# A third PSUM bank for the attention output, and inverses written over the row sums

### What does this kernel compute?

```python
h = x + attn(layernorm(x)) @ Wo      # q, k with rotary embedding; softmax(q k^T / sqrt(128)), causal
out = h + lora_experts(layernorm(h))
```

### Which lines change?

Three output banks (4, 5, 7) are used in turn in the first seven stages, two (4, 5) in the last. Bank 7 is also the bank of V's transposes, so two waits are added between these users. There are three `esum`, and `rcp` of a tile is written over the `esum` of that tile; Ln no longer waits for the output of the tile before, and the first sum of a tile waits for the output of three tiles before.

```diff
-    esum = [at(f"esum{i}", 512, F32R, ES + 2048 * i) for i in range(2)]
+    esum = [at(f"esum{i}", 512, F32R, ES + 2048 * i) for i in range(3)]
-    rcp = at("rcp", 512, F32, RC)
+    rcp = [at(f"rcp{i}", 512, F32, ES + 2048 * i) for i in range(3)]
...
+    def obank_no(t):
+
+        return (4, 5, 7)[t % NT % 3] if t < 7 * NT else 4 + t % 2
+
+    def obank_of(t):
+        return bank[obank_no(t)]
+
+    def obank_before(t):
+
+        return max([x for x in range(max(0, t - NT), t) if obank_no(x) == obank_no(t)], default=-1)
...
-            if i == 0 and t >= 2:
-                e.wait_ge(s_ao, t - 1)
+            if i == 0 and obank_before(t) >= 0:
+                e.wait_ge(s_ao, obank_before(t) + 1)
+            if i == 0 and tp == 2 and t < 7 * NT:
+                e.wait_ge(s_ve, 4 * k + 4)
...
-            nc.tensor.matmul(obank[t % 2], vt[:, i * 128:(i + 1) * 128], ering[step % 4][:, :],
+            nc.tensor.matmul(obank_of(t), vt[:, i * 128:(i + 1) * 128], ering[step % 4][:, :],
...
+            if k and c == "V" and g == 0:
+                e.wait_ge(s_ao, k * NT)
...
-            if t:
-                e.wait_ge(s_ao, t)
-            nc.scalar.activation(rcp[:, :], nbank, AF.Ln).then_inc(s_ln, 1)
+            nc.scalar.activation(rcp[t % 3][:, :], nbank, AF.Ln).then_inc(s_ln, 1)
             e.wait_ge(s_ln, t + 1)
-            nc.scalar.activation(rcp[:, :], rcp[:, :], AF.Exp, scale=-1.0).then_inc(s_rcp, 1)
+            nc.scalar.activation(rcp[t % 3][:, :], rcp[t % 3][:, :], AF.Exp, scale=-1.0).then_inc(s_rcp, 1)
...
-            if i <= 1 and t >= 2:
-                e.wait_ge(s_n, t - 1)
+            if i <= 1 and t >= 3:
+                e.wait_ge(s_ao, t - 2)
...
-            nc.vector.tensor_tensor(qtile(k, g, jl), heads4(obank[t % 2]), heads4(rcp[:, :]),
+            nc.vector.tensor_tensor(qtile(k, g, jl), heads4(obank_of(t)), heads4(rcp[t % 3][:, :]),
```

More of the change, by code:

```diff
@@ L314, in row_sums @@
                 e.wait_ge(s_ln, t)
-            nc.tensor.matmul(nbank, onesr[:, :], esum[t % 2][:, :],
+            nc.tensor.matmul(nbank, onesr[:, :], esum[t % 3][:, :],
                              start=True, stop=True).then_inc(s_n, 1)
@@ L731, in accumulate @@
                 return
-            if i <= 1 and t >= 2:
-                e.wait_ge(s_n, t - 1)
+            if i <= 1 and t >= 3:
+                e.wait_ge(s_ao, t - 2)
             if i == 0:
-                nc.vector.tensor_copy(esum[t % 2][:, :], er[:, :]).then_inc(s_es, 1)
+                nc.vector.tensor_copy(esum[t % 3][:, :], er[:, :]).then_inc(s_es, 1)
             elif i == 1:
-                nc.vector.tensor_tensor(esum[t % 2][:, :], ering[(step - 1) % 4][:, :], er[:, :],
+                nc.vector.tensor_tensor(esum[t % 3][:, :], ering[(step - 1) % 4][:, :], er[:, :],
                                         OP.add).then_inc(s_es, 1)
@@ L740, in accumulate @@
                 e.wait_ge(s_es, adds_at(step) - 1)
-                nc.vector.tensor_tensor(esum[t % 2][:, :], esumf[t % 2], er[:, :],
+                nc.vector.tensor_tensor(esum[t % 3][:, :], esumf[t % 3], er[:, :],
                                         OP.add).then_inc(s_es, 1)
```

### Where does the old version spend its time?

One profiled execution on the slowest core, in us unless ns is written; L12 is line 12 of the kernel. 1 busy time (PEld: TensorE's weight loads), 2 busy tenths in 40 slices (PEclk: granted clock), 3 DMA queues, 4 the chain that ended last, 5 costly groups with the idle time before them and its releaser, 6 DMA issues.

```text
span 3122.3 us, 45393 instructions; the slowest of 8 cores (3116.2 to 3122.3 us)
## 1 busy us (share of the span) xinstructions
PE 2886.8 (92%) x13289; PEld 1306.9 (42%) x13556; DVE 1552.2 (50%) x2529; ACT 1223.6 (39%) x1701; POOL 328.8 (11%) x450
## 2 busy tenths in 40 slices
PE   1669899999999989989989989999999999999997
PEld 1334344444444434434434434444444444444442
DVE  3643477377377367367467457545534213213314
ACT  3650265266266266266266356355520000001000
POOL 0000011110100101101100000001111111111110
PEclk9879999999999999999999999999999999999997
DMA  7522243643634724544553221253448657756754
GB/s 223 196 78 41 34 58 46 84 50 51 83 47 57 80 49 62 69 60 62 61 68 52 35 38 35 51 204 135 143 161 267 230 184 250 233 184 200 243 185 152
DMA packets 109459, 354.36 MB, mean 113 GB/s; under 512 B 12456, under 2 KB 12456, under 8 KB 90024
## 3 DMA queue, kind: packets, MB, share of 16 engines
q1 hardware_dynamic: 62856, 266.45, 24.7%
q0 software_dynamic: 46368, 85.00, 23.0%
HBM read 388.14 MB, written 81.79 MB: 151 GB/s over the span
## 4 chain that ended last, share of the span: by engine, by line
PE 85%; DVE 5%; issue 4%; ACT 3%; DMA 2%; DVEq 0%; ACTq 0%; SPq 0%; POOLq 0%
PE bank L436 40%; PE bank L467 28%; PE bank L293 7%; PE bank L307 7%; DMA tri_sb<-tri 1%; ACT e L554 1%; PE bank L364 1%; DVE bst L668 1%; ACT xsn L515 1%; PE bank L372 1%; PE bank L315 1%; DVE t L704 1%; DVE t L702 1%; DVE q L749 1%; DVE t L701 1%
## 5 line engine op out<-in xcount | busy, mean ns | idle before, releaser
L436 PE MATMUL bank<-xnT,wb 128*128 128x512 bf16 x6035 | 1503.0, 383 | 31.6 <-ACT xnT L526 19.7
L554 ACT ACTIVATE e<-bank,small 128x512 bf16<-128x512 f32 x1088 | 841.6, 776 | 605.6 <-PE bank L293 475.3
L436 PEld LDWEIGHTS bank<-xnT,wb 128*128 128x128 bf16 x6144 | 605.0, 99 | 736.5 <-issue 52.3
L467 PE MATMUL bank<-aoT,wo 128*128 128x512 bf16 x3504 | 839.1, 379 | 4.4 <-issue 0.9
L741 DVE TENSOR_TENSOR esum<-esum,e 128x512 fp32r<-128x512 f32 x840 | 580.8, 691 | 306.1 <-ACT e L554 254.1
L467 PEld LDWEIGHTS bank<-aoT,wo 128*128 128x128 bf16 x3584 | 344.8, 98 | 417.5 <-issue 17.0
L307 PE MATMUL bank<-e,vt 128*128 128x512 bf16 x1021 | 390.8, 383 | 72.8 <-DVE q L749 41.5
L293 PE MATMUL bank<-q,kt 128*128 128x512 bf16 x1088 | 415.7, 382 | 3.3 <-DVE q L717 2.3
L583 ACT ACTIVATE sq<-d 128x512 f32<-128x512 bf16 x124 | 77.8, 627 | 670.4 <-DVE d L788 670.4
L1010 POOL DMA_DIRECT2D wb<-wqkv x192 | 102.3, 534 | 1844.0 <-PE bank L436 1803.9
L762 DVE TENSOR_TENSOR h<-bank,h 128x512 f32<-128x512 f32 x128 | 88.0, 688 | 398.6 <-PE bank L467 392.3
(11 more groups left out here) (81 smaller groups left out, 1171.8 us busy)
## 6 DMA issues: line engine op xcount, KB each, us to landing
wo<-wos SPq DMA_DIRECT2D x128, 1024.0 KB, 4.9
wb<-wqkv POOLq DMA_DIRECT2D x192, 256.0 KB, 9.4
xs<-x SPq DMA_DIRECT2D x16, 2048.0 KB, 9.3
wos<-wo POOLq DMA_DIRECT2D x128, 256.0 KB, 12.9
h<-xt SPq DMA_DIRECT2D x128, 256.0 KB, 5.0
out<-h SPq DMA_DIRECT2D x128, 256.0 KB, 7.4
aod<-q SPq DMA_DIRECT2D x28, 512.0 KB, 2.6
aoT<-aod SPq DMA_DIRECT2D x4, 3584.0 KB, 17.2
```

What stands on the lines that cost most here:

```text
L436: m = nc.tensor.matmul(pbank[n % 2], wblk[blk_slot(b)][:, (ci % 8) * 128:(ci % 8 + 1) * 128], xchunk(g, ci), start=(ci == 0), stop=(ci == ...
L467: m = nc.tensor.matmul(pbank[u % 2], wob[u % NW][:, ci * 128:(ci + 1) * 128], src, start=(ci == 0), stop=(ci == NCH - 1))
L554: nc.scalar.activation(ering[step % 4][:, :], sbank[step % 2], AF.Exp, bias=cvals[:, 3:4], scale=cvals[:, 2:3]).then_inc(s_ex, 1)
```

### How long did it take before?

| | |
|---|---|
| time, median of 3 runs | 3127.68 us (3125.71 to 3127.91) |
| the profiled execution's own time | 3123.85 us |
| its span | 3122.3 us (cores 3116.2 to 3122.3) |
| TensorE matmul busy | 2886.8 us, 92% |
| VectorE busy | 1552.2 us, 50% |
| ScalarE busy | 1223.6 us, 39% |
| GpSimd busy | 328.8 us, 11% |
| chain that ended last | TensorE 85%, VectorE 5%, issue 4%, ScalarE 3%, DMA 2% |
| granted TensorE clock, mean of the core | 0.978 |

### What happened to the run time?

Change in run time: -1.1%.

The changed kernel takes 3092.61 us (median) against 3126.69 us for the kernel before: 34.1 us less, a ratio of 0.9889 with a 95% interval of 0.9871 to 0.9907. The profiled execution took 3092.42 us; its span is 3090.9 us on the slowest core, 3084.2 to 3090.9 us over the eight. In some executions one die ran at a visibly lower clock and took longer: the ratios leave these out, while the medians count them, which moves no median by more than 1.3 us.

What follows compares the result with a forecast made beforehand. TensorE, busy 92% of the span, was taken as the bound, so only its idle time could be won. 4.0 us a stage in seven stages gave 28 us, less 3 us: 3103 us, range 3093 to 3115.

Steps and rivals of the forecast that it cites:

- the fifth tile's wait of 2.58 us: At a stage's start, TensorE's second wait, for a later normalised output: forecast to go altogether, winning 2.58 us a stage.
- the third tile's wait of 2.54 us: At a stage's start, TensorE's wait for its output bank: forecast to go, with some 1.6 us of mask wait following.
- The sum for a stage: Start of each of seven stages: 2.54 + 2.58 + 0.8 (a wait for an exponential) - 1.6 - 0.3 is 4.0 us won.
- The 0.3 us set aside for row sums that wait for Ln: At a stage's start, row sums would wait for ScalarE's Ln: 0.3 us a stage subtracted from the gain.
- the clock, which the prediction put at nothing: TensorE's clock had no term in the forecast, which said only TensorE's idle time can be won.
- the 3 us taken off: Over the whole kernel, a denser stage leaves VectorE less slack and more mask waits: 3 us off the 28 us gain.
- the 28 us of the forecast before its deduction: Gain of 4.0 us a stage at the starts of seven of eight stages, before 3 us were taken off.
- The way to slower: VectorE falls behind at every rotary block; mask waits grow from 27.3 to 75 us, about 3135 us; slower by over 0.2%: 0.03.

### Why was the prediction right in direction and too small?

The forecast was 3103 us, 24 us faster, with a range of 3093 to 3115 us; measured were 3092.61 us, 34.1 us faster and just beyond the fast end of the range. The main cause of the gain is that TensorE no longer waits, at the start of seven of the eight stages, for an output bank that VectorE has yet to read. The recorded idle time ahead of the product with V went from 72.8 to 43.7 us, 29.1 us. When one of these waits alone, that of the fifth tile, was put back into the changed kernel, the time went to 3123.8 us. The rest of the gain, 4 to 6.5 us, is time that TensorE no longer spends at half its clock; this part the prediction did not have.

Point by point:

- **Where the waits go.** It was forecast that the fifth tile's wait of 2.58 us goes altogether, and that the third tile's wait of 2.54 us shrinks to some 1.6 us, because the next tick needs the mask behind the same rotary block. Both were right: the fifth tile's wait is gone, the third tile's became 1.67 us in every one of the seven stages. With the third tile's wait put back alone, the waits grew by 0.98 us a stage and not by 2.6 us.
- **The sum for a stage.** 4.0 us were forecast; the distance from a stage's first product with V to that of its fifth tile went from 20.06 to 15.89 us, 4.17 us in the second stage of the slowest core. Seven such stages make 29.2 us. The last stage, which was counted as nothing, reaches its fifth tile no earlier on any core. The 0.3 us set aside for row sums that wait for Ln did not show as a wait.
- **The step that failed most: the clock, which the prediction put at nothing.** It said that only TensorE's idle time can be won, and priced a wait at its length. But the granted clock falls to half (0.50, the lower of its two levels) at idle time of TensorE, and each fall costs 1.7 us. Before the change 16.4 us to a core went that way, after it 12.4 us, so 4 us of the gain are clock. That the idle time is the cause was shown on the fifth tile's wait: put back empty it cost 31.2 us, 18.2 us of them the wait and 12.8 us the clock (25.2 us lost); with ten extra matmuls in the wait, the product starting hardly earlier, the time fell from 3123.8 to 3102.8 us and the loss to 6.2 us. The Trainium skill, page "TensorE: Matmul & The Clock Gate", section "What's actually happening", describes a gate that sets this clock by how busy TensorE has recently been, with 1.2 and 2.4 GHz as its two levels. The traces agree: of two stretches of equal work the one with a fall took 125.5 instead of 123.8 us, and filling a wait kept the clock at 1.00 where it had been 0.83.
- **The second step that failed: the 3 us taken off** because a denser stage would leave VectorE less slack and more waits for the mask. Behind the fifth tile nothing changed: the later waits for the mask are 1.45, 2.38 and 0.41 us in a stage, before and after. The total for the mask rose from 27.3 to 39.3 us because of the seven waits of 1.67 us, which the sum had already counted.
- **How far the sum closes.** 29.2 us of waits and 4 us of clock make 33.2 us, against 34.1 us measured, but that is closer than the evidence: in the two profiled executions themselves the mean span of the eight cores fell by 31.5 us (3119.2 to 3087.7), which leaves 27.5 us for the waits. Over all executions that the ratios count and that are on record core by core (24 before, 3 after) the mean span fell by 33.0 us, and the time lost to the clock over the whole span, (1 - clock) x span, by some 6.5 us (69.0 to 62.5, from clocks rounded to 0.001), which leaves 26.5 us. So the waits are worth some 27 us, close to the 28 us of the forecast before its deduction, and the clock 4 to 6.5 us. Why the waits of one stage, times seven, come out 2 us higher was not followed up.
- **The way to slower.** That waits for the mask would grow to 75 us did not happen; they are 39.3 us.
- **Which part of the change does it.** The prediction counted both parts in one sum. The three banks alone brought 22.8 us (3102.8 against 3125.6 us). The inverses written over the row sums brought nothing alone (3126.8 us, ratio 1.000), as TensorE, held by its bank, sent the next scores too late (the next exponential waited 2.02 us for them) for ScalarE to use its freedom. On top of the three banks they are worth the other 10 us: without them TensorE, now early, runs into waits of 0.37 and 1.20 us a stage for ScalarE.

What stays open: why one and the same 2.38 us wait for the mask is followed by a fall of the clock in some stages and cores and not in others. And that the change loses less to the clock is read from its traces and clocks; which of the waits removed accounts for which fall was not taken apart by a run. The traces show only what stands next to a fall: of the 77 falls of the eight cores before the change (340 to 2380 us), 52 have an output wait of 2.5 to 2.7 us as the longest wait next to them; of the 47 falls after it, 8, all in the last stage, have an output wait and 29 the 2.38 us wait for the mask.

### What carries over to other kernels?

An engine that takes its work in order and waits for a buffer gained here from one more buffer only up to the next thing that the same late producer owed it: look one tick further (a 2.54 us wait left 1.67 us behind) before adding up the waits. A relaxation can be worth nothing alone and 10 us on top of another (here the inverses, on top of the three banks), if it only matters once the other has made the bound engine early. And where TensorE is the bound, price an idle stretch of a few microseconds at its length and the half-clock time that may follow: here 18 us of empty waiting cost 31 us.

### What did the runs show of the hardware?

The clock fell at short waits: in all seven traces the longest wait of TensorE next to any fall from 340 to 2380 us is 2.8 us. With only one wait of 2.6 us put back at the start of each of seven stages (and 1.67 us of waiting 6 us ahead of it), a core lost 25.2 us to the clock, more than the 16.4 us of the kernel before, which waits longer in all (5.9 instead of 4.3 us in the same ticks). So the loss does not simply grow with the total of idle time; how it lies matters. And work that computes nothing new made the kernel 21.0 us faster than the same wait left empty. Nor is the loss the same each time the same kernel runs: with the fifth tile's wait put back, core 2 took 3114.8 to 3119.0 us at a mean granted clock of 0.976 in five executions, and 3107.3 to 3108.3 us at 0.980 in four. A loss read from a single trace holds for that execution.
